# Graph network kernel, placing of edges: the second product of every second set moves from GpSimd to ScalarE

## The chip, the cores and the metric

The kernel runs on one core of one Trainium2 chip. The metric is the device time of one execution in microseconds (us), the median of several runs. The engines of the core run side by side: TensorE (PE, its weight loads as PEld), VectorE (DVE), ScalarE (ACT), GpSimd (POOL), and SyncE (SP), which issues transfers. They wait for each other by semaphores.

## The reference

The reference sends 3125 nodes with 128 features through four graph layers in a row: a two-layer graph transformer with 8 edge types, a GraphSAGE mean, a gated graph network of three rounds, and a two-layer graph attention. All use the same 50000 edges (`src`, `dst`, `edge_type_8`). Cut to its outline:

```python
def reference(x, src, dst, edge_type_8, node_type_8, ...):
    # agg = segment_sum(alpha[..., None] * m, dst, num_segments=n), and the like,
    # in each layer, over the same 50000 edges
    ...
```

The change touches nothing of these layers. It lies in the sorting of the edges ahead of them: edges are put into 416 tiles of 128, so that all edges of a tile have their `dst` in one block of 128 nodes.

## The kernel before

The program is a row of stages. Each is a block of engine programs with a barrier at its end, so a stage starts when all engines have left the one ahead of it. `bucket_edges` is the first long stage. Its first part lays the 50000 edges out as 125 partitions x 400 columns (`EP`, `ET`) and works out for each edge the tile (`tcol`) and the place in it (`pcol16`). Its second part, where the change is, places the edges: from each column of 125 edges, matmuls scatter two values per edge into PSUM banks 0 and 1, 128 places x 416 tiles each. `U` is the edge's node and type in its upper bits plus 1; `W` holds the lower bits and the place of `dst` in its block of nodes.

The 400 columns go in sets of four (`PER`), and a loop iteration holds four sets (`SETS`), each with buffers of its own: 25 iterations, 100 sets. The text below numbers the sets of an iteration 0 to 3 and calls 0 and 2 even, 1 and 3 odd. Each set takes these steps:

- DVE compares the places of four columns with 0..127 in one instruction (L312, `oh_p`, the narrow comparison, 125x512), then the tile of each column with 0..415 (L317, `oh_t`, the wide comparison, 125x416, four instructions). It first waits until TensorE has used the set's buffers of the iteration before (`s_used`).
- ACT multiplies `oh_p` by `U`, column by column (L355, four instructions with a per-partition scale), into `put[:, h, 0]`.
- POOL multiplies `oh_p` by `W`, all four columns in one instruction (L365), into `put[:, h, 1]`.
- PE, column by column, waits for `oh_t`, `U`'s product and `W`'s product, and adds two matmuls of 416 columns into the two banks (L340).

After the loop PE closes the banks with two more matmuls (L344), and DVE copies them (L323, L324). The next stage, `sort_tiles`, begins behind a barrier with L441 on DVE.

The order of the work is that of the code on each engine; nothing is reordered, and the only links are the semaphores.

Of the kernel before, what the change touches and what calls it, by code (L numbers as in the profile page):

```python
# [12 lines left out]
ACT = mybir.ActivationFunctionType  # L13
AX = mybir.AxisListType
ds = bass.ds
# [66 lines left out]
def free(eng, *sems, by=1):  # L82

    for sem in sems:
        eng.sem_inc(sem, by)
# [63 lines left out]
def bucket_edges(nc, k, order, key_d, node_d, type_d, name, refine):  # L149
# [9 lines left out]
    with ExitStack() as ctx:  # L159
        def sb(n, shape, dt):  # L160
            return ctx.enter_context(nc.sbuf_tensor(f"{name}_{n}", shape, dt))

        def sem(n):
            return ctx.enter_context(signal(nc, f"{name}_{n}"))
# [8 lines left out]
        W = sb("W", [EP, ET], F32)  # L173
# [117 lines left out]
        PER, SETS = 4, 4  # L291
        oh_t = sb("oh_t", [EP, SETS, PER, T], F16)
        oh_p = sb("oh_p", [EP, SETS, PER, P], F16)
        put = sb("put", [EP, SETS, 2, PER, P], F16)
        s_oh = [sem(f"s_oh{h}") for h in range(SETS)]
        s_u = [sem(f"s_u{h}") for h in range(SETS)]
        s_w = [sem(f"s_w{h}") for h in range(SETS)]
# [7 lines left out]
        with nc.Block() as block:  # L305
# [22 lines left out]
            @block.tensor  # L328
            def _(pe):
                free(pe, *s_used)  # L330
                for v in range(2):
                    pe.matmul(k.psum[:, v, 0:T], k.zeros16[0:EP, :], k.iota16[0:EP, :], start=True, stop=False)
                with pe.Fori(0, ET // (SETS * PER)) as i:
                    for h in range(SETS):
                        for u in range(PER):
                            pe.wait_ge(s_oh[h], i * (PER + 1) + (u + 2))
                            pe.wait_ge(s_u[h], i * PER + (u + 1))
                            pe.wait_ge(s_w[h], i + 1)
                            for v in range(2):
                                last = pe.matmul(k.psum[:, v, 0:T], put[:, h, v, u, :], oh_t[:, h, u, :],  # L340
                                                 start=False, stop=False)
                        last.then_inc(s_used[h], 1)
                for v in range(2):
                    last = pe.matmul(k.psum[:, v, 0:T], k.zeros16[0:EP, :], k.iota16[0:EP, :], start=False, stop=True)  # L344
                last.then_inc(s_put, 1)

            @block.scalar
            def _(act):
                with act.Fori(0, ET // (SETS * PER)) as i:
                    for h in range(SETS):  # L350
                        act.wait_ge(s_used[h], i + 1)
                        for u in range(PER):
                            act.wait_ge(s_oh[h], i * (PER + 1) + 1)
                            act.nop(nofuse=True)
                            act.activation(put[:, h, 0, u, :], oh_p[:, h, u, :], ACT.Copy,  # L355
                                           scale=U[:, ds(i * (SETS * PER) + (h * PER + u), 1)]).then_inc(s_u[h], 1)

            @block.gpsimd
            def _(pool):
                with pool.Fori(0, ET // (SETS * PER)) as i:  # L360
                    for h in range(SETS):
                        pool.wait_ge(s_used[h], i + 1)
                        pool.wait_ge(s_oh[h], i * (PER + 1) + 1)
                        pool.nop(nofuse=True)
                        pool.tensor_tensor(put[:, h, 1, :, :], oh_p[:, h, :, :],  # L365
                                           over_last(W[:, ds(i * (SETS * PER) + h * PER, PER)], P),
                                           ALU.mult).then_inc(s_w[h], 1)
# [2309 lines left out]
```

## Time and profile before

| | |
|---|---|
| median of 3 runs | 5292.96 us (5291.84 to 5293.22) |
| the profiled execution's own time | 5297.89 us |
| span of the profile, first to last instruction | 5296.1 us |
| busy over the span | PE 73%, DVE 64%, PEld 45%, ACT 27%, POOL 27% |
| granted TensorE clock, mean | 0.794 of full speed |
| the placing stage, first narrow comparison to the end of the last copy | 117.8 to 354.5 us |
| POOL busy in that stage | 115.84 us in 100 instructions |

The profile is one execution. Its busy shares are averages over stages that have different limits; this case is about one stage, some 4.5% of the span, so the timeline of that stage says more than the page. Where the timeline merges equal instructions, "x4" is their count and the second number the time from the first start to the last end. Instructions of one engine overlap by a part of their duration, so the distance from start to start is what one costs in a row of them, and it is shorter than its duration.

### The profile page before, as it was taken

What the parts mean: (1) busy time and instruction counts of PE and PEld (TensorE: products, weight loads), DVE (VectorE), ACT (ScalarE), POOL (GpSimd) and SP (SyncE); (2) the same over time, 40 slices, a digit from 0 to 9 for tenths busy, and PEclk for the clock granted to TensorE, in tenths of its full rate; (3) what the DMA queues carried; (4) which work ended last, traced back from release to release, by engine and by line L of the source; (5) the groups of instructions that cost most, each with busy time, mean ns of one, the idle gap of its engine ahead of it and who ended that gap; (6) DMA issues with size and microseconds to landing.
All of it is one profiled execution on the core that took longest, in us unless ns stands there. A gap on an engine that the chain in (4) does not pass through costs nothing. (4 is left out here: it accounts for less than half of the span.)

```text
span 5296.1 us, 80516 instructions
## 1 busy us (share of the span) xinstructions
PE 3844.8 (73%) x20188; PEld 2391.5 (45%) x20242; DVE 3410.1 (64%) x6968; ACT 1427.3 (27%) x3288; POOL 1425.5 (27%) x1385
## 2 busy tenths in 40 slices
PE   2678788887795666789666667849999377773576
PEld 0335443333344665434555534434444355552465
DVE  8997776766555777764677776740111366667798
ACT  2530000111022333112333313320110255552355
POOL 0430000000006777100777700000000377770000
PEclk7985699998896677789666678979999666666778
DMA  0000201122136666205666607938555355552441
GB/s 5 0 0 0 109 35 67 82 106 103 54 159 197 181 183 182 35 13 213 178 184 181 170 13 237 336 117 290 191 189 197 103 162 157 162 160 47 152 120 52
DMA packets 339212, 678.58 MB, mean 128 GB/s; under 512 B 49532, under 2 KB 239997, under 8 KB 316541
## 3 DMA queue, kind: packets, MB, share of 16 engines
q1 hardware_dynamic: 275421, 498.68, 27.9%
q0 software_dynamic: 63648, 178.14, 12.4%
q8 instruction: 72, 1.18, 0.1%
q14 instruction: 71, 0.58, 0.0%
HBM read 509.90 MB, written 166.75 MB: 128 GB/s over the span
## 5 line engine op out<-in xcount | busy, mean ns | idle before, releaser
L975 POOL DMA_INDIRECT g_e_got<-relation_table,g_e_idx x832 | 808.7, 972 | 722.6 <-issue 687.3
L975 POOL DMA_INDIRECT ga_e_got<-gat_table,ga_e_idx x416 | 470.6, 1131 | 1269.9 <-ACT ga_e_idx L895 1144.1
L1752 PE MATMUL psum<-adj_hot_s,adj_hot_d 128*128 128x512 bf16 (+1 forms) x2860 | 612.7, 373 | 113.7 <-issue 89.8
L1075 PE MATMUL psum<-g_e_wtd,g_e_hot 128*128 128x136 f32 x1664 | 546.0, 433 | 90.5 <-DVE g_e_wtd L1233 89.2
L1752 PEld LDWEIGHTS psum<-adj_hot_s,adj_hot_d 128*128 128x128 bf16 x2912 | 272.0, 101 | 454.8 <-issue 147.2
L1075 PE MATMUL psum<-ga_e_wtd,ga_e_hot 128*128 128x260 f32 x832 | 392.2, 601 | 115.9 <-DVE ga_e_wtd L1233 115.6
L1728 DVE TENSOR_SCALAR adj_hot_s<-adj_wide,adj_node 128x3200 bf16<-128x3200 f16 x416 | 435.7, 1047 | 0.2 <-issue 0.2
L1075 PEld LDWEIGHTS psum<-g_e_wtd,g_e_hot 128*128 128x128 f32 x1664 | 377.7, 283 | 113.4 <-DVE g_acc L1246 49.5
L1027 PE MATMUL psum<-g_q,g_e_hot_q 128*128 x2496 | 379.2, 277 | 63.9 <-DVE g_e_prod L1114 44.7
L2007 PE MATMUL psum<-ggn_adj_buf,ggn_M 128*128 128x512 f32 (+1 forms) x1050 | 403.7, 547 | 2.8 <-PEq L645 2.8
L1027 PEld LDWEIGHTS psum<-g_q,g_e_hot_q 128*128 128x128 bf16 x2496 | 287.8, 127 | 120.6 <-issue 69.3
L901 ACT ACTIVATE g_e_msg<-g_e_got 128x512 f32<-128x512 f32 x208 | 131.0, 630 | 703.5 <-DVE g_e_wtd L1233 642.7
L1114 DVE TENSOR_TENSOR g_e_prod<-g_e_got,psum 128x512 f32<-128x512 f32 x208 | 142.8, 687 | 237.8 <-DMA g_e_got<-relation_table,g_e_idx 237.3
L2007 PEld LDWEIGHTS psum<-ggn_adj_buf,ggn_M 128*128 128x128 f32 x1050 | 188.3, 191 | 218.2 <-issue 218.2
L2451 PE MATMUL psum<-gat_h,gd_w 128*128 128x129 f32 x1250 | 212.8, 334 | 88.1 <-DVE gd_w L2371 84.8
L1769 ACT ACTIVATE adj_cum<-psum 128x1024 f32<-128x1024 f32 (+1 forms) x75 | 74.0, 1060 | 747.2 <-PE psum L1752 747.2
L1406 PE MATMUL psum<-g_p_xm,g_p_w 128*128 128x512 f32 (+1 forms) x672 | 262.2, 554 | 8.5 <-DVE g_p_xm L1466 8.5
L2022 DVE COPY ggn_a_t<-psum 128x512 f32<-128x512 f32 x9 | 6.2, 692 | 400.3 <-PE psum L2007 400.3
L1246 DVE TENSOR_TENSOR g_acc<-g_acc,psum 128x136 f32 x832 | 240.5, 289 | 34.5 <-DVE g_acc L1246 27.9
L1727 DVE TENSOR_SCALAR adj_hot_d<-iota,by_dst_local 128x128 bf16<-128x128 f16 x416 | 105.6, 254 | 218.9 <-PE psum L1752 169.9
L2451 PEld LDWEIGHTS psum<-gat_h,gd_w 128*128 128x128 f32 x1250 | 191.3, 238 | 109.7 <-DVE gd_w L2371 108.1
L1075 PEld LDWEIGHTS psum<-ga_e_wtd,ga_e_hot 128*128 128x128 f32 x832 | 180.9, 267 | 131.1 <-issue 104.5
(493 smaller groups left out, 6860.3 us busy)
## 6 DMA issues: line engine op xcount, KB each, us to landing
ggn_adj_buf<-adjacency_t SPq DMA_DIRECT2D x75, 1600.0 KB, 7.1
relation_table<-g_p_out SPq DMA_DIRECT2D x50, 1024.0 KB, 3.8
adjacency<-adj_cum SPq DMA_DIRECT2D x25, 1600.0 KB, 5.2
gd_ring<-adjacency_t SPq DMA_DIRECT2D x125, 320.0 KB, 3.0
g_e_hot_q<-by_dst_gather SPq DMA_DIRECT2D x208, 128.0 KB, 3.5
g_e_hot<-by_dst_scatter SPq DMA_DIRECT2D x52, 512.0 KB, 4.3
g_e_hot_p<-by_dst_gather SPq DMA_DIRECT2D x208, 128.0 KB
nb_cum<-adjacency SPq DMA_DIRECT2D x25, 1024.0 KB, 12.6
```

The lines of the kernel that those rows point to most:

```text
L901: act.activation(msg[:, b, q, :, :], got[:, q, :, lo:hi], ACT.Copy).then_inc(s_kept[q], 1)
L975: pool.indirect_dma_start(got[:, q, u, :], None, table[:, :], bass.IndirectOffsetOnAxis(ap=idx[:, q, u:u + 1], axis=0)).then_inc(s_got[q], 16)
L1027: last = pe.matmul(k.psum[:, Q_BANK + q % 2, u * qw:(u + 1) * qw], hot_q[:, q, u * P:(u + 1) * P], queries[:, part, ds(tile_of * qw, qw)], ...
L1075: pe.matmul(k.psum[:, SUM_BANK + u, 0:FW], hot[:, b, q * GRP + u, :], wtd[:, q, u, :], start=True, stop=True).then_inc(s_sum[u], 1)
L1114: dve.tensor_tensor(pr, got[:, q, :, 0:D], ps, ALU.mult).then_inc(s_used[q], 1)
L1246: dve.tensor_tensor(to, to, k.psum[:, SUM_BANK + u, 0:FW], ALU.add).then_inc(s_acc[u], 1)
L1406: last = pe.matmul(k.psum[:, b, 0:m], w[:, which, t, :], xm[:, i % 2, at:at + m], start=t == 0, stop=t == types - 1)
L1727: dve.tensor_scalar(hot_d[:, h, u, :], k.iota16[:, 0:P], order.local[:, t], None, ALU.is_equal)
L1728: dve.tensor_scalar(hot_s[:, u % RING, :], wide[:, :], node[:, t], None, ALU.is_equal)\
L1752: last = pe.matmul(k.psum[:, b, 0:n], hot_d[:, h, u, :], hot_s[:, u % RING, at:at + n], start=False, stop=False, skip_group_check=True)
L2007: pe.matmul(k.psum[:, b, 0:n], M[:, j, :], stream.buf[:, q, at:at + n], start=j == 0, stop=j == NT - 1).then_inc(stream.s_used, 1)
L2451: last = pe.matmul(k.psum[:, 2 * (b % 2) + u // 3, (u % 3) * C:(u % 3 + 1) * C], w[:, g % BUF, u * P:(u + 1) * P], h[:, t, 2:D + 3], start ...
```

## The change

In the odd sets the second product (`oh_p` by `W`) is no longer made by POOL but by ACT, in four instructions of one column each, every one behind the first product of the same column. POOL's loop visits the even sets only. PE's wait for `s_w` counts one per set in even sets, as before, and one per column in odd sets.

```diff
@@ -335,7 +335,10 @@
                         for u in range(PER):
                             pe.wait_ge(s_oh[h], i * (PER + 1) + (u + 2))
                             pe.wait_ge(s_u[h], i * PER + (u + 1))
-                            pe.wait_ge(s_w[h], i + 1)
+                            if h % 2 == 0:
+                                pe.wait_ge(s_w[h], i + 1)
+                            else:
+                                pe.wait_ge(s_w[h], i * PER + (u + 1))
                             for v in range(2):
                                 last = pe.matmul(k.psum[:, v, 0:T], put[:, h, v, u, :], oh_t[:, h, u, :],
                                                  start=False, stop=False)
@@ -354,11 +357,14 @@
                             act.nop(nofuse=True)
                             act.activation(put[:, h, 0, u, :], oh_p[:, h, u, :], ACT.Copy,
                                            scale=U[:, ds(i * (SETS * PER) + (h * PER + u), 1)]).then_inc(s_u[h], 1)
+                            if h % 2 == 1:
+                                act.activation(put[:, h, 1, u, :], oh_p[:, h, u, :], ACT.Copy,
+                                               scale=W[:, ds(i * (SETS * PER) + (h * PER + u), 1)]).then_inc(s_w[h], 1)
 
             @block.gpsimd
             def _(pool):
                 with pool.Fori(0, ET // (SETS * PER)) as i:
-                    for h in range(SETS):
+                    for h in range(0, SETS, 2):
                         pool.wait_ge(s_used[h], i + 1)
                         pool.wait_ge(s_oh[h], i * (PER + 1) + 1)
                         pool.nop(nofuse=True)
```

On ACT, set 1 of the loop's body (`bd_` is the stage's prefix of tile names, ISA and REGISTER_ALU rows are address arithmetic and waits of the queue). Before:

```order
L355 ISA
L355 ACTIVATE bd_put<-bd_oh_p,bd_U 125x128
L355 ISA
L355 ACTIVATE bd_put<-bd_oh_p,bd_U 125x128
L355 ISA
L355 ACTIVATE bd_put<-bd_oh_p,bd_U 125x128
L355 ISA
L355 ACTIVATE bd_put<-bd_oh_p,bd_U 125x128
```

The same set on ACT in the changed kernel, its first two columns and the start of the third; L358 is the old L355 and L361 the new line:

```order
L358 ISA
L358 ACTIVATE bd_put<-bd_oh_p,bd_U 125x128
L361 REGISTER_ALU
L361 ACTIVATE bd_put<-bd_oh_p,bd_W 125x128
L358 ISA
L358 ACTIVATE bd_put<-bd_oh_p,bd_U 125x128
L361 REGISTER_ALU
L361 ACTIVATE bd_put<-bd_oh_p,bd_W 125x128
L358 ISA
```

Behind each product with `U` now stands one with `W` and one address step; eight ACTIVATEs in an odd set where there were four, and four as before in an even one.

On POOL, the whole body of the loop before, four sets:

```order
L365 ISA
L365 TENSOR_TENSOR bd_put<-bd_oh_p,bd_W 125x512
L365 ISA
L365 TENSOR_TENSOR bd_put<-bd_oh_p,bd_W 125x512
L365 ISA
L365 TENSOR_TENSOR bd_put<-bd_oh_p,bd_W 125x512
L365 ISA
L365 TENSOR_TENSOR bd_put<-bd_oh_p,bd_W 125x512
L360 REGISTER_ALU
L360 COMPARE_AND_BRANCH
```

And in the changed kernel, sets 0 and 2:

```order
L371 ISA
L371 TENSOR_TENSOR bd_put<-bd_oh_p,bd_W 125x512
L371 ISA
L371 TENSOR_TENSOR bd_put<-bd_oh_p,bd_W 125x512
L366 REGISTER_ALU
L366 COMPARE_AND_BRANCH
```

Two of POOL's four instructions of an iteration are gone, and nothing took their place there. DVE's and PE's instructions are the same and in the same order.

## Rows read from the trace of the kernel before

**Rows 1.** The page: its first line, and slices of 132 us.

```profile
span 5296.1 us, 80516 instructions
...
PE   2678788887795666789666667849999377773576
...
DVE  8997776766555777764677776740111366667798
...
PEclk7985699998896677789666678979999666666778
```

**Rows 2.** Waits of 118 to 353 us: who waited for whom, total us, times, longest.

```profile
POOL bd_put L365 <- DVE bd_oh_t L317: 116.8, 1, 116.8
...
PE psum L340 <- DVE bd_oh_t L317: 57.9, 73, 0.8
POOL bd_put L365 <- DVE bd_oh_p L312: 28.5, 24, 1.2
...
PE psum L340 <- POOL bd_put L365: 17.2, 25, 1.0
```

**Rows 3.** Busy by engine: first sets, the rest of the stage, what follows.

```profile
118.00:124.00 6.00, 4.93 (x15) 1.97 (x16) 6.00 (x14) 3.22 (x11) 2.91 (x3) 0.53 0.00 1
124.00:354.00 230.00, 154.97 (x790) 69.50 (x788) 228.23 (x489) 124.49 (x391) 112.93 (x98) 1.00 0.00 0
354.00:600.00 246.00, 209.52 (x1743) 132.63 (x1743) 190.17 (x167) 9.53 (x52) 0.00 (x0) 0.50 0.12 47
```

**Rows 4.** DVE's timeline, one set and the next one's start: start, us.

```profile
134.17 0.68 DVE L312 TENSOR_TENSOR bd_oh_p<-iota,bd_pcol 125x512 f16<-125x512 f16 x1
134.77 0.31 DVE L317 TENSOR_SCALAR bd_oh_t<-iota,bd_tcol 125x416 f16<-125x416 f16 x1
135.01 0.31 DVE L317 TENSOR_SCALAR bd_oh_t<-iota,bd_tcol 125x416 f16<-125x416 f16 x1
135.25 1.10 DVE L317 TENSOR_SCALAR bd_oh_t<-iota,bd_tcol 125x416 f16<-125x416 f16 x1
136.27 0.32 DVE L317 TENSOR_SCALAR bd_oh_t<-iota,bd_tcol 125x416 f16<-125x416 f16 x1
136.50 0.68 DVE L312 TENSOR_TENSOR bd_oh_p<-iota,bd_pcol 125x512 f16<-125x512 f16 x1
```

**Rows 5.** All wide comparisons of the stage, by line: min/median/max ns.

```profile
L317 DVE TENSOR_SCALAR bd_oh_t<-iota,bd_tcol x400: 310/317/1107, 118.4 to 351.2; 125x416 f16<-125x416 f16 x134
```

**Rows 6.** ACT's and POOL's timeline of the same set.

```profile
135.01 0.40 ACT L355 ACTIVATE bd_put<-bd_oh_p,bd_U 125x128 f16<-125x128 f16 x1 [1.06 <-issue]
135.32 0.39 ACT L355 ACTIVATE bd_put<-bd_oh_p,bd_U 125x128 f16<-125x128 f16 x1
135.61 0.39 ACT L355 ACTIVATE bd_put<-bd_oh_p,bd_U 125x128 f16<-125x128 f16 x1
135.90 0.39 ACT L355 ACTIVATE bd_put<-bd_oh_p,bd_U 125x128 f16<-125x128 f16 x1
...
135.06 1.16 POOL L365 TENSOR_TENSOR bd_put<-bd_oh_p,bd_W 125x512 f16<-125x512 f16 x1 [1.17 <-issue]
```

**Rows 7.** Timeline, first and last narrow comparison of the stage.

```profile
117.80 0.69 DVE L312 TENSOR_TENSOR bd_oh_p<-iota,bd_pcol 125x512 f16<-125x512 f16 x1 [0.81 <-PEq L85]
...
349.06 0.68 DVE L312 TENSOR_TENSOR bd_oh_p<-iota,bd_pcol 125x512 f16<-125x512 f16 x1
```

**Rows 8.** Timeline from the last set to the next stage.

```profile
349.90 1.28 ACT L355 ACTIVATE bd_put<-bd_oh_p,bd_U 125x128 f16<-125x128 f16 x4 [1.06 <-issue]
349.94 1.16 POOL L365 TENSOR_TENSOR bd_put<-bd_oh_p,bd_W 125x512 f16<-125x512 f16 x1 [1.17 <-issue]
...
351.25 1.57 PE L340 MATMUL psum<-bd_oh_t,bd_put 125*128 125x416 f16 x8 [0.77 <-DVE bd_oh_t L317]
...
352.66 0.52 PE L344 MATMUL psum<-iota,zeros 125*128 125x416 f16 x2
...
355.01 0.23 DVE L441 CAST st_ident<-ident 128x128 f16<-128x128 f32 x1 [0.53 <-PEq L305]
```

**Rows 9.** PE at the lower clock in the stage's first sets.

```profile
120.24 0.90 PE L340 MATMUL psum<-bd_oh_t,bd_put 125*128 125x416 f16 x2
120.94 0.55 PE L340 MATMUL psum<-bd_oh_t,bd_put 125*128 125x416 f16 x1
```

## The prediction, made before the changed kernel ran

> **What bounds the kernel now.** I read the page first. Its first line gives the span, and its slices show that the stage of the change lies in slices 0 to 2 (132 us each), where DVE reads 9, 7 and 7 and PE 6, 7 and 8 [rows 1]; no later slice touches the change. Averages over the span say nothing here, so the next view is the table of waits over the stage. POOL waited 116.8 us once for it to begin, so the stage is entered through a barrier, and DVE appears nowhere in that table as the one that waits (the one wait of DVE is the 0.81 us at its start [rows 7]). The waiting is done by PE: 57.9 us for the wide comparisons of DVE, 17.2 us for POOL's product [rows 2]. The table of busy time says the same: from 124 to 354 us DVE is busy 228.23 of 230 us, PE 154.97, ACT 124.49, POOL 112.93 [rows 3]. DVE is the bound. The stage is left through a barrier too: the next stage's first instruction on DVE starts at 355.01 us, behind PE's last matmuls and DVE's two copies [rows 8]. What is taken off DVE here therefore comes off the end of the kernel, one for one, as far as no other engine of the stage takes over.
>
> Then the timeline of one set, instruction by instruction. DVE starts the narrow comparison at 134.17, the wide ones at 134.77, 135.01, 135.25 and 136.27, and the next narrow one at 136.50 [rows 4]. So the narrow one costs a step of 0.60 us, two of the wide ones 0.24, the last 0.23, and the third 1.02. The third does the same work on the same shape; it lasts 1.10 us where its neighbours last 0.31. Over the stage the median of the 400 is 317 ns and the longest 1107 [rows 5], and the long one is the third in every set of the timeline. What is different while it runs is in the timeline of POOL: its product starts at 135.06 and lasts 1.16 us, to 136.22, and the third comparison starts at 135.25, in the middle of it [rows 6]. The surplus is 1.02 - 0.24 = 0.78 us a set. The steady distance of sets is (349.06 - 117.80) / 99 = 2.336 us [rows 7].
>
> **The change, part by part.**
>
> *POOL's product leaves the odd sets.* I take the surplus of 0.78 us as the price of POOL's access to SBUF against DVE's. Without it an odd set costs DVE 0.60 + 3 x 0.24 + 0.23 = 1.55 us, and a pair (even, odd) 2.336 + 1.55 = 3.89 us instead of 4.67. From the first narrow comparison to the last there are 99 steps; 50 begin at an even set, 49 at an odd one. Saved: 49 x 0.78 = 38.2 us. Below, this is bounded by nothing (were the surplus not POOL's); above by the same 0.78, since no other step of the set is longer than its like.
>
> For the mechanism the Trainium skill has a rule (SBUF — State Buffer, section Who interferes with whom): VectorE in a two-port mode and GpSimd share a pair of ports, whoever comes first holds it for the whole instruction, and the other stands still until then. The trace agrees in kind: the third comparison starts inside POOL's 1.16 us and gets long. It agrees less in size: by the rule its work could begin only at 136.22, and it ended at 136.35, which leaves 0.13 us for a comparison whose neighbours take 0.31. Priced as the full overlap, 136.22 - 135.25 = 0.97 us a set, the rule would make 49 x 0.97 = 47.5 us and a time near 5245.6; I go by the measured step.
>
> *Four more products on ACT in each odd set.* ACT's starts are 135.01, 135.32, 135.61, 135.90 [rows 6]: a step of 0.31 behind an idle engine, then 0.29, although each lasts 0.39. The new ones have the same shape, the same kind of scale operand and the same input, so they take the same step; the address arithmetic between them is done by the queue ahead of the engine. A pair then costs ACT 0.31 + 11 x 0.29 = 3.50 us against DVE's 3.89. That is covered, with 0.39 us to spare in each pair; ACT would become the bound if its mean step rose above 3.89 / 12 = 0.324 us. What gets late is worked out in one pair, from the start of its even set: ACT starts 0.84 us behind a narrow comparison (135.01 - 134.17). The odd narrow comparison starts at 2.34, ACT's eight run from 3.18 to 5.5. The next even set's `oh_p` is ready at 3.89 + 0.84 = 4.73, so ACT begins it 0.8 us late, at 5.5, and is through with it at 6.7. The next odd set wants ACT at 3.89 + 3.18 = 7.07, so the lateness does not add up.
>
> *PE.* PE takes an odd set column by column behind ACT's second product, two matmuls every 0.58 us, and is done about 6.0 us behind the pair's start. A matmul's step at full clock is (1.57 - 0.34) / 7 = 0.175 us [rows 8], 1.40 us a set and 2.8 us a pair, under 3.89. DVE comes back to an odd set's buffers two pairs (7.8 us) behind its own start there, at 10.1; PE let them go at 6.1. So neither DVE nor ACT meets a wait on `s_used`. In the first 6 us the granted clock is mostly the lower one, 0.53 on the mean [rows 3], and a matmul's step is (120.94 - 120.24) / 2 = 0.35 us [rows 9]; the four buffers took that up before, and take it up now, as PE asks at most 2.8 us a set there for two or three sets.
>
> *POOL* keeps the even sets at the same distance behind the narrow comparison (0.89 us), so those cost DVE what they did.
>
> *The tail.* The last set is an odd one, and here ACT's eight lie bare. Before: POOL's product ended 2.05 us behind the last narrow comparison (349.94 + 1.16 - 349.06), PE's first matmul was there at 2.19, and its closing ones at 3.60 [rows 7, 8]. After: ACT's last product starts at 0.84 + 0.31 + 6 x 0.29 = 2.89 and ends at 3.28, PE's last column follows 0.14 us behind it and takes 0.35, so the closing matmuls come at 3.77. Cost: 0.2 us.
>
> Sum: 38.2 - 0.2 = 38.0 us. Against the profiled execution's own span, 5296.1 - 38.0 = 5258.1, with some 1.8 us around it (5297.9). The median of the runs shown is 4.9 us below the profiled time, and the saving is the same there: 5292.96 - 38.0 = 5255.0 us, 0.7% less. A change of 0.2% (10.6 us) is about what a measurement of this kernel can tell from none.
>
> What is not in the sum: later stages. Their code and data are unchanged, but the granted clock changes level in them many times, and a start 38 us earlier moves those edges against the work. The runs before spread by 1.4 us with all that in them, so I allow 4 us either way. The stage right behind ran at the lower level from its start (0.50 from 354 to 600 us [rows 3]) and should do so again.
>
> **The rivals.**
>
> *ACT becomes the bound.* If its instructions did not overlap when they come eight in a row, or the second scale cost more, the step would lie between 0.29 and the full 0.39 us. At 0.39 a pair costs 12 x 0.39 = 4.68 us, as much as before: 5293, no change. At 0.34 it is 4.08, and the saving 49 x 0.59 = 29: 5264. For it: nothing in the trace shows eight in a row. Against it: within four the step is 0.29 already at the second and does not grow. The Trainium skill (ScalarE: Activation LUTs, section Rules for kernel authors) says that multiplications belong on VectorE rather than ScalarE; by the rows ACT's share still fits under DVE's. Chance 0.06, most of it partial.
>
> *The long comparison is not POOL's doing.* No row shows a set without POOL; the surplus could hang on the set itself (its third instruction, a write into buffers). Then DVE keeps 2.336 us a set, and the time is 5293. Against it: the same instruction with the same operands stands beside it in the first, second and fourth place and lasts 0.31. Chance 0.04.
>
> *The clock falls, and it is slower.* PE's work would be cut into pairs of matmuls with short pauses in odd sets. If the granted clock were at the lower level through the stage, PE would need 8 x 0.35 = 2.8 us a set, 280 us in all instead of 233.6, and be the bound: +46 us, 5339. It decides from the share x of low clock at which 3.89 + x (5.6 - 3.89) reaches 4.67: x = 0.46. Against it: the clock stayed at the upper level from 124 to 354 us with pauses of 0.77 us in each set [rows 3, 8], and PE's load rises from 1.40 in 2.336 us to 2.8 in 3.89. Chance 0.02.
>
> *Something later moves by more than I allow*, up or down: 0.02.
>
> **How the numbers follow.** The forecast has 0.86, and the time is its: 5255. Its own range is 5250 to 5260; taking in the partly bound ACT (a step of 0.335, 4.02 us a pair, gives 5261) and a few us of edges moving gives 5248 to 5263, with about 0.12 outside. Faster by over 0.2%: 0.86 + most of the partial case and half of the last = 0.93. Within 0.2%: 0.04, from the long comparison that stays and the full ACT bound. Slower: 0.03, from the clock and the rest.
>
> **What would show it.** In the timeline of DVE the third wide comparison of odd sets lasts 0.31 us, that of even sets still 1.10; narrow comparisons stand 2.34 and 1.55 us apart in turn. POOL has 50 products. ACT shows 600 products in the stage with a step of 0.29, and a pause of about 0.4 us a pair. The table of waits still has no DVE that waits, PE's wait for POOL shrinks and a wait for ACT's product takes its place. The stage is about 198 us long. It would be wrong if DVE appears as waiting for `s_used`, if ACT shows no pause, or if the clock in the stage is below 1.00.

## The result, and the profile after

The changed kernel takes 5239.46 us (median of 4, 5239.13 to 5240.89), beside 5292.4 us for the kernel before on the same chip (4 runs, 5288.99 to 5293.22): a ratio of 0.9904, with an interval of 0.9892 to 0.9917. The forecast was 5255.0 with a range down to 5248. The kernel is 52.9 us faster where 38.0 were expected. The direction was right, and 15 us came from somewhere that the sum did not hold.

First the stage that the change touches. The page of after, first line, then the busy times from 124 to 315 us (busy us of PE, PEld, DVE, ACT and POOL, each with its count, then granted clock, DMA share, GB/s):

```profile
span 5239.1 us, 80766 instructions
```

```profile
124.00:315.00 191.00, 170.92 (x789) 59.83 (x787) 188.30 (x487) 176.41 (x586) 55.44 (x48) 1.00 0.00 0
```

DVE is still busy all the time (188.3 of 191 us); ACT went from 54% [rows 3] to 92%, POOL from 49% to 29%, and the clock stayed at its upper level. Next the timeline of DVE, an odd set and then an even one (start, duration):

```profile
135.63 0.68 DVE L312 TENSOR_TENSOR bd_oh_p<-iota,bd_pcol 125x512 f16<-125x512 f16 x1
136.23 1.03 DVE L317 TENSOR_SCALAR bd_oh_t<-iota,bd_tcol 125x416 f16<-125x416 f16 x4
137.18 0.68 DVE L312 TENSOR_TENSOR bd_oh_p<-iota,bd_pcol 125x512 f16<-125x512 f16 x1
137.78 1.81 DVE L317 TENSOR_SCALAR bd_oh_t<-iota,bd_tcol 125x416 f16<-125x416 f16 x4
...
139.52 0.68 DVE L312 TENSOR_TENSOR bd_oh_p<-iota,bd_pcol 125x512 f16<-125x512 f16 x1
```

The odd set takes 137.18 - 135.63 = 1.55 us, its four wide comparisons 1.03 together; the even one 139.52 - 137.18 = 2.34, its four 1.81, as in [rows 4]. The surplus is 0.78 us, and it is gone exactly where POOL's product is gone. ACT's and POOL's timeline of the same stretch:

```profile
136.47 0.40 ACT L358 ACTIVATE bd_put<-bd_oh_p,bd_U 125x128 f16<-125x128 f16 x1 [0.28 <-issue]
136.78 0.39 ACT L361 ACTIVATE bd_put<-bd_oh_p,bd_W 125x128 f16<-125x128 f16 x1
137.07 0.39 ACT L358 ACTIVATE bd_put<-bd_oh_p,bd_U 125x128 f16<-125x128 f16 x1
...
138.07 1.16 POOL L371 TENSOR_TENSOR bd_put<-bd_oh_p,bd_W 125x512 f16<-125x512 f16 x1 [2.73 <-issue]
```

ACT's steps are 0.31 and then 0.29 us, eight in a row as four in a row [rows 6], and it rests 0.28 us once a pair. PE, its weight loads and POOL wait so from 118 to 316 us (us in total, times, longest):

```profile
PEld psum L343 <- issue: 76.4, 198, 0.5
...
POOL bd_put L371 <- DVE bd_oh_p L312: 65.8, 24, 2.7
PEld psum L343 <- DVE bd_oh_t L317: 21.3, 52, 0.6
PEld psum L343 <- POOL bd_put L371: 15.8, 25, 1.7
...
PEld psum L343 <- ACT bd_put L358: 2.9, 15, 0.2
...
PE psum L343 <- POOL bd_put L371: 1.0, 1, 1.0
```

Inside the loop DVE waits for nobody. The first and the last narrow comparison, PE's closing matmuls and the next stage's first instruction answer to [rows 7, 8]:

```profile
117.72 0.69 DVE L312 TENSOR_TENSOR bd_oh_p<-iota,bd_pcol 125x512 f16<-125x512 f16 x1 [0.81 <-PEq L85]
```

```profile
310.62 0.68 DVE L312 TENSOR_TENSOR bd_oh_p<-iota,bd_pcol 125x512 f16<-125x512 f16 x1
...
314.40 0.51 PE L347 MATMUL psum<-iota,zeros 125*128 125x416 f16 x2
...
316.74 0.23 DVE L447 CAST st_ident<-ident 128x128 f16<-128x128 f32 x1 [0.52 <-PEq L305]
```

First to last: 192.90 us instead of 231.26, so 38.36 saved. Closing matmuls 3.78 us behind the last narrow comparison instead of 3.60. The next stage starts 38.27 us earlier. Up to here the profile is the predicted one to a few tenths of a microsecond.

Then the rest of the span, stage by stage. One stage that the change does not touch has another length: the edge stage of the attention layer (names `ga_e_...`). In it POOL gathers one row for each edge with an indirect DMA, 16 in a round, 26 rounds; DVE weights what was gathered, 1024 columns at a time (`weigh`, L1239 after, L1233 before); ACT, among much else, copies running peaks out (`ga_peaks`, L926 and L920), eight in a group. The first and the last gather, before and then after:

```profile
4183.82 0.94 POOL L975 DMA_INDIRECT ga_e_got<-gat_table,ga_e_idx  x1 [1143.50 <-ACT ga_e_idx L895]
...
4779.86 0.95 POOL L975 DMA_INDIRECT ga_e_got<-gat_table,ga_e_idx  x1 [0.30 <-issue]
```

```profile
4138.99 0.94 POOL L981 DMA_INDIRECT ga_e_got<-gat_table,ga_e_idx  x1 [1139.98 <-ACT ga_e_idx L901]
...
4721.06 0.95 POOL L981 DMA_INDIRECT ga_e_got<-gat_table,ga_e_idx  x1 [0.30 <-issue]
```

From the first start to the last end that is 597.0 us before and 583.0 after: 14.0 us. With the 38.3 of the placing stage it makes 52.3 us, beside 52.9 between the medians. The two profiled executions are 57.0 us apart (5296.1 and 5239.1); of the other 4.7 us, 6.6 lie between the two stages, less 1.8 behind them. The groups of POOL's instructions (count, then busy us and mean ns of one, then idle time before them by releaser), before and after:

```profile
L975 POOL DMA_INDIRECT ga_e_got<-gat_table,ga_e_idx x416 | 470.6, 1131 | 1269.9 <-ACT ga_e_idx L895 1144.1 <-issue 125.2 <-ACT ga_e_msg L901 0.6
```

```profile
L981 POOL DMA_INDIRECT ga_e_got<-gat_table,ga_e_idx x416 | 456.6, 1098 | 1266.4 <-ACT ga_e_idx L901 1140.3 <-issue 122.1 <-ACT ga_e_msg L907 4.0
```

The 14.0 us are in the gathers' own durations: 470.6 - 456.6. Most last 0.95 us in both kernels, some up to 2.0; over 1.3 us last 83 before and 69 after. So on balance 14 gathers fewer are about 1 us too long. Why, the experiments had to say.

### The profile page after: what moved, and what is told of

Its sections match the earlier page's. It is cut to its first block and busy times, and to the rows that moved or that the text cites. A ratio compares the mean times of both kernels' runs of the same rounds, so it can differ in the third digit from the quotient of the medians.

```text
span 5239.1 us, 80766 instructions
## 1 busy us (share of the span) xinstructions
PE 3834.5 (73%) x20188; PEld 2355.7 (45%) x20242; DVE 3369.8 (64%) x6968; ACT 1480.5 (28%) x3488; POOL 1354.3 (26%) x1335
## 5 line engine op out<-in xcount | busy, mean ns | idle before, releaser
L981 POOL DMA_INDIRECT ga_e_got<-gat_table,ga_e_idx x416 | 456.6, 1098 | 1266.4 <-ACT ga_e_idx L901 1140.3
L1081 PE MATMUL psum<-g_e_wtd,g_e_hot 128*128 128x136 f32 x1664 | 530.7, 421 | 93.8 <-DVE g_e_wtd L1239 90.4
L1081 PE MATMUL psum<-ga_e_wtd,ga_e_hot 128*128 128x260 f32 x832 | 387.9, 595 | 110.7 <-DVE ga_e_wtd L1239 110.5
L1081 PEld LDWEIGHTS psum<-g_e_wtd,g_e_hot 128*128 128x128 f32 x1664 | 363.5, 273 | 120.1 <-DVE g_acc L1252 54.7
L1071 PE MATMUL psum<-g_e_top,g_e_hot_p 128*128 128x16 bf16 x832 | 54.3, 175 | 264.1 <-DVE g_e_diff L1231 143.6
```

The source lines that it names most:

```text
L981: pool.indirect_dma_start(got[:, q, u, :], None, table[:, :], bass.IndirectOffsetOnAxis(ap=idx[:, q, u:u + 1], axis=0)).then_inc(s_got[q], 16)
L1081: pe.matmul(k.psum[:, SUM_BANK + u, 0:FW], hot[:, b, q * GRP + u, :], wtd[:, q, u, :], start=True, stop=True).then_inc(s_sum[u], 1)
```

## The experiments

Two questions. Is the 0.78 us a set really POOL's? And what shortens a stage 3.8 ms later, on a program whose code there is the same? My first theories on the second: it hangs on the time at which the stage is reached; or on what POOL did before; or on where ACT's program lies, since the change puts 16 instructions more into it (8 products and 8 of address arithmetic). In what follows "placing" is the time from the first narrow comparison to the start of the next stage's L447, or what stands in its place, and "edge stage" the time from its first gather to the end of its last. Intervals (95%) are of the ratio to the kernel before, which ran beside each experiment. Its single times lie up to 14 us apart (5284.39 to 5298.61 in the 13 beside e9 to e12), so the length of a stage in the profile says more than the time of one run. The length of a stage is from one profiled execution of each kernel.

### Later by a pause, or the same time with dead work

**e1_pause**: the changed kernel, with a pause of DVE behind the stage.

```diff
+                c.enter(0, 2)
+                with dve.Fori(0, 29) as i:
+                    c.offset = i * 2
+                    for v in range(2):
+                        c.link(dve.tensor_copy(k.pair[:, :, v], k.psum[:, v, 0:T]))
+                c.leave(29)
```

> The changed kernel with a pause of about 38 us on DVE at the end of the placing stage (29 times the two copies of the PSUM banks that stand there anyway), so that all later stages start as late as before the change; ACT's and POOL's instructions are those of the changed kernel. The attention layer's edge stage took 597.0 us before the change and 583.0 after. Theory T, that this gain hangs on the time at which the stage is reached: it takes 597 again, and the kernel about 5239.5 + 38 + 14 = 5291 us. Theory L, that it hangs on the instructions ahead of it on ACT or POOL: it stays 583, and the kernel takes about 5277 us. Theory J, that each execution settles one way or the other by chance: times of single executions lie at both.

Measured: 5284.23 us (10 runs), interval 0.9982 to 1.0001. The pause came out at 48 us, not 38, as a copy costs a step of 0.83 us with its loop. Placing 247.1 us, so the next stage starts about 10 us later than before. The edge stage starts at 4182.5 us, within 1.3 us of where it started in before (4183.8; 4139.0 in after), and still lasts 582.2. The time at which the stage is reached is not the cause.

**e2_dead**: the kernel before, in which ACT makes the product with the second value in odd sets too, into a buffer that nothing reads; POOL still makes the real one. (PE also waits once in each odd set until these products are through, which the lines below leave out.)

```diff
+                            if h % 2 == 1:
+                                last = act.activation(dead[:, h, u, :], oh_p[:, h, u, :], ACT.Copy,
+                                                      scale=W[:, ds(i * (SETS * PER) + (h * PER + u), 1)])
```

> The kernel before, in which ACT also makes the second product in the odd sets, but into a buffer that nobody reads; POOL still makes all of them, and its result is used. ACT has the same number of rows as in the changed kernel, POOL those of before. Placing stage: POOL's product stands in every set, so DVE stays at 2.336 us a set and the stage at about 236.7 us; if ACT's load were what costs, it would be longer. ACT has 12 products in 4.67 us, 3.5 us of work. Attention edge stage: theory T gives 597 us and 5292 in all; theory L, if ACT's rows are what matters, 583 and about 5278; if POOL's, 597 and 5292.

Measured: 5270.71 us, interval 0.9956 to 0.9975. Placing 237.4 us, as before (237.2): ACT's extra products take nothing and give nothing there, and the 38 us come from POOL's product alone. But the edge stage lasts 582.3 us. Dead work on ACT, 3.8 ms ahead of it, makes the kernel about 20 us faster (13 to 23 by the interval), and 14.7 of that is the edge stage.

### How much ACT can carry, and POOL's program

**e3_all_act**: ACT makes both products in every set; POOL's block is gone.

```diff
-                            if h % 2 == 1:
+                            if True:
```

> The changed kernel with the second product of the even sets on ACT too, eight products in every set and none on POOL. DVE alone would need 1.55 us a set. With ACT's step of 0.29 us, eight cost 2.33 us a set and ACT is the bound: the stage takes 100 x 2.33 + some 4 = 237 us, as before the change, and DVE appears as waiting for PE's release. If ACT's products did not overlap (0.39), it would be 3.1 us a set, 312 us. Kernel: 5292 us with the attention edge stage at 597, 5278 with it at 583 (theory L), for theory T 5292.

Measured: 5289.0 us, interval 0.9988 to 1.0007. Placing 237.4, edge stage 595.2. The rival "ACT is the bound" is seen here; its row of busy times from 124 to 340 us, and the wait of DVE in the same stretch:

```profile
124.00:340.00 216.00, 188.51 (x744) 47.57 (x741) 153.58 (x469) 216.00 (x742) 0.00 (x0) 1.00 0.00 0
```

```profile
DVE bd_oh_p L312 <- PE psum L340: 62.4, 91, 0.7
```

ACT is busy 216.00 of 216 us, and DVE waits 91 times for buffers. With no POOL the gain is lost to ACT: the alternation of the change is what lets ACT carry the rest.

**e4_pool_pad**: the changed kernel, with four more instructions in POOL's program.

```diff
+                for n in range(4):
+                    pool.memset(wl[:, n:n + 1], 0)
```

> The changed kernel with four one-column memsets on POOL behind its loop in the placing stage, while POOL waits for the barrier anyway: POOL has as many rows as before the change, at no time. Placing stage as changed, 197.5 us. Attention edge stage: theory T 583 us, kernel 5239.5; theory L by POOL's rows 597 us and 5253; theory L by ACT's rows 583 us and 5239.5.

Measured: 5237.61 us, interval 0.9886 to 0.9919; placing 199.1, edge stage 582.4. POOL's program is not what matters.

**e5_mix**: POOL makes nothing. ACT makes the second product of columns 0 and 1, DVE that of columns 2 and 3 in one instruction with the comparison.

```diff
+                            if u >= 2:
+                                dve.tensor_scalar(put[:, h, 1, u, :], k.iota16[0:EP, 0:P], pcolf[:, t], W[:, t],
+                                                  ALU.is_equal, ALU.mult).then_inc(s_oh[h], 1)
```

> No product on POOL at all: of the second product ACT makes columns 0 and 1 of every set, and DVE makes columns 2 and 3 by itself, comparison and product in one instruction of 128 columns. ACT then has six products a set, 6 x 0.29 = 1.75 us, and DVE its 1.55 us plus two short instructions of 0.12 to 0.2 us each, 1.8 to 1.95 us a set: DVE stays the bound, and the placing stage takes 185 to 199 us, 0 to 14 us less than in the changed kernel. No wide comparison is long any more. If the long comparison had another cause than POOL it would stay, at 2.3 us or more a set. Attention edge stage: ACT has as many rows as the changed kernel, so theory L gives 583 us. Kernel 5226 to 5240 us.

Measured: 5237.52 us, interval 0.9884 to 0.9917. Placing 203.6 us, where the expectation had 185 to 199. A miss, and the timeline of DVE says why:

```profile
141.12 0.32 DVE L320 TENSOR_SCALAR bd_put<-iota,bd_pcolf,bd_W 125x128 f16<-125x128 f16 x1
141.34 0.33 DVE L322 TENSOR_SCALAR bd_oh_t<-iota,bd_tcol 125x416 f16<-125x416 f16 x1
141.58 0.32 DVE L320 TENSOR_SCALAR bd_put<-iota,bd_pcolf,bd_W 125x128 f16<-125x128 f16 x1
141.80 0.33 DVE L322 TENSOR_SCALAR bd_oh_t<-iota,bd_tcol 125x416 f16<-125x416 f16 x1
142.04 0.69 DVE L314 TENSOR_TENSOR bd_oh_p<-iota,bd_pcol 125x512 f16<-125x512 f16 x1
```

The instruction on 128 columns, which compares and multiplies, costs a step of 0.22 us, nearly as much as the one on 416 (0.24). But no comparison is long: without POOL's product the 0.78 us surplus is gone from every set. Its edge stage lasts 579.2 us, with 62 gathers over 1.3 us; the 3 to 4 us below the others with 16 more on ACT are not explained.

### Where ACT's program lies

Instructions that do nothing useful, at the end of ACT's first part of the program, far ahead of the stage of the change. The number after the name is how many.

```diff
+                    for n in range(16):
+                        act.activation(pad[:, n:n + 1], k.ones[0:1, 0:1], ACT.Copy)
```

> The kernel before with 16 one-element copies on ACT ahead of the placing stage, while ACT waits some 70 us for DVE: ACT's code behind them lies 16 instructions later, as in the changed kernel, and nothing takes longer. Placing stage 237 us as before. Theory L (ACT's rows): attention edge stage 583 us instead of 597, adjacency stage 986 instead of 992, kernel near 5271 us. If it was something else in the dead products of the experiment before: 597, 992 and 5291.

> The same with 32 copies. The kernel with all second products on ACT had 32 rows more than the one before, and its attention edge stage took 595.2 us and its adjacency stage 990.7. Theory L, that the shift of ACT's code decides: 595 to 597 and 991 again, kernel near 5290 us. If any added row helped: 583 and 5271.

> The changed kernel with 16 such copies on ACT, 32 rows more than before the change in all. Placing stage 199 us as in the changed kernel. Theory L: the attention edge stage goes back to 595 to 597 us and the adjacency stage to 991, and the kernel takes 5253 to 5258 us, which is what the placing stage alone gives. If the gain belongs to the moved products: 583 and 5239.

> The kernel before with 8 copies on ACT instead of 16. If ACT's pause sits at a fixed place of its code store, it moves by 8 instructions against the program. The pause of 0.3 us inside the peaks group (8 pairs of an address step and a copy) should then stand at another place: 4 copies earlier or later, or outside the group. The edge stage takes 582 us if it still falls ahead of the weights of that round, 596 if it does not.

> With 24 copies. As with 8: the pause moves by 8 instructions against the run with 16. Edge stage 582 us if it falls between the peaks group's start and the weights, 596 otherwise.

Measured (e14 to e16 are one run each):

| kernel | more on ACT than before | placing | edge stage | gathers over 1.3 us | time | interval |
|---|---|---|---|---|---|---|
| before | 0 | 237.2 | 597.0 | 83 | 5292.4 | |
| e14_before_8 | 8 | 237.3 | 596.8 | 82 | 5291.48 | |
| e6_before_16 | 16 | 237.2 | 582.0 | 66 | 5274.34 | 0.9954 to 0.9979 |
| after | 16 | 199.0 | 583.0 | 69 | 5239.46 | 0.9892 to 0.9917 |
| e15_before_24 | 24 | 237.2 | 596.0 | 83 | 5294.52 | |
| e7_before_32 | 32 | 237.3 | 596.5 | 83 | 5290.01 | 0.9989 to 1.0008 |
| e8_after_16 | 32 | 199.1 | 596.0 | 82 | 5253.19 | 0.9914 to 0.9948 |
| e16_before_144 | 144 | 237.2 | 583.3 | 69 | 5276.46 | |

The edge stage has two lengths, and the number of instructions on ACT ahead of it picks one: 16 and 144 the short one, 0, 8, 24 and 32 the long one. The kernels above agree: e1, e2 and e4 have 16 more and 582.2 to 582.4 us, e3_all_act has 32 more and 595.2. The buffer that the copies write is the same one in e6, e7, e14 and e15, so it is not what decides. 144 is 16 + 128, so the choice may come back after 128; that was seen once. e8_after_16 is the change with the other length: 5253.19 us, 36.9 below the kernel before on its chip, which is close to the 38 us of the placing stage alone, and lies beside the forecast of 5255.0. The expectations for e6 to e8 also spoke of the adjacency stage, which I took for a second thing moved by the code. From the next stage's first instruction to the last one that works on the adjacency matrix it is 989.0 us in before and 985.8 in after, but 985.1 in e7 (32 more), 983.3 in e8 and 988.7 in e13_best below. It follows no count, and that reading fell.

What ACT does otherwise shows in its waits, the same row in after and in e6_before_16:

```profile
ACT ga_peaks L926 <- ACT ga_peaks L926: 3.2, 13, 0.4
```

```profile
ACT ga_peaks L923 <- ACT ga_peaks L923: 3.2, 13, 0.4
```

Within a group of eight copies ACT pauses longer than usual, 13 times, once for two rounds. Between two copies it is idle for 0.12 us as a rule; in a pause for 0.40 and 0.42 us the first two times, and for 0.21 to 0.25 us the other eleven. What comes behind is later by about 0.3 us twice, and by about 0.1 us otherwise. (The expectations below speak of a pause of 0.3 us throughout; that is the size of the first two.) e16 has the row too (3.0, 13, 0.4), and e1, e2, e4 and e5 have it with 3.2, 13, 0.4. In the kernels with the long stage the row stands for 3 pauses at most (before 0.4 us in 1, e14 0.8 in 3, e15 0.5 in 2), and e3, e7 and e8 have none. What a pause does to POOL is seen in the timeline around one group of copies, first in after:

```profile
4241.60 1.18 ACT L926 ACTIVATE ga_peaks<-ga_e_runs 128x4 f32 x4
...
4243.20 1.20 ACT L926 ACTIVATE ga_peaks<-ga_e_runs 128x4 f32 x4 [0.42 <-ACT ga_peaks L926]
...
4244.63 0.32 ACT L951 ACTIVATE ga_e_wtd<-ga_e_below,ones 128x16 f32<-128x16 f32 x1
4244.76 0.95 POOL L981 DMA_INDIRECT ga_e_got<-gat_table,ga_e_idx  x1 [0.30 <-issue]
...
4244.99 1.23 DVE L1239 TENSOR_TENSOR ga_e_wtd<-ga_e_msg,ga_e_wtd 128x1024 f32<-128x1024 f32 x1 [2.12 <-ACT ga_e_wtd L951]
```

and in e8_after_16, where there is none:

```profile
4239.05 2.50 ACT L929 ACTIVATE ga_peaks<-ga_e_runs 128x4 f32 x8
...
4241.78 0.32 ACT L954 ACTIVATE ga_e_wtd<-ga_e_below,ones 128x16 f32<-128x16 f32 x1
...
4242.14 1.23 DVE L1242 TENSOR_TENSOR ga_e_wtd<-ga_e_msg,ga_e_wtd 128x1024 f32<-128x1024 f32 x1 [1.83 <-ACT ga_e_wtd L954]
4242.23 1.95 POOL L984 DMA_INDIRECT ga_e_got<-gat_table,ga_e_idx  x1 [0.30 <-issue]
```

Counted from the first copy, POOL's gather begins at 3.16 us in the one and 3.18 in the other. ACT's weights come at 3.03 and 2.73, so DVE's weighting begins at 3.39 and 3.09: behind the gather, or 0.09 ahead of it. Where the gather began first it lasts 0.95 us. Where the weighting began first, 1.95. The pause makes DVE late, and late is good here. One of the shorter pauses does the same; after, two rounds later:

```profile
4287.40 1.18 ACT L926 ACTIVATE ga_peaks<-ga_e_runs 128x4 f32 x4
...
4288.80 1.20 ACT L926 ACTIVATE ga_peaks<-ga_e_runs 128x4 f32 x4 [0.22 <-ACT ga_peaks L926]
...
4290.56 0.94 POOL L981 DMA_INDIRECT ga_e_got<-gat_table,ga_e_idx  x1 [0.30 <-issue]
4290.58 1.23 DVE L1239 TENSOR_TENSOR ga_e_wtd<-ga_e_msg,ga_e_wtd 128x1024 f32<-128x1024 f32 x1 [1.93 <-ACT ga_e_wtd L951]
```

Gather at 3.16 us again, weighting at 3.18 instead of 3.09: 0.02 behind is enough.

All gathers of the stage bear this out. In before each of the 83 long ones began 0.06 to 0.73 us behind the start of a weighting that was still running, and each ended 0.81 to 0.83 us behind that weighting's end. None of the 323 that began with no weighting running lasted over 0.96 us. In rounds of even number (from 0) the same places are long in before and after, 46 gathers. In those of odd number, the ones behind a pause, the first and the fourth gather were long 22 times and are so never in after; the eighth was long 3 times and is not; the fifth, once before, is long 12 times. That is 37 before and 23 after, which is the whole of the 14.

### The collision itself

If the gathers are long because a weighting of 1.22 us stands in their way, a weighting in pieces must shorten them, and the pause must stop mattering. The weighting in 4 pieces, on after (e9_split4) and on before (e11_before_split4), and in 2 on after (e10_split2):

```diff
+                        parts = 4 if score != "dot" else 1
+                        n = GRP * heads // parts
+                        for j in range(0, GRP * heads, n):
+                            last = dve.tensor_tensor(to[:, j:j + n, 0:hw], of[:, j:j + n, :],
+                                                     to[:, j:j + n, hw:HW].to_broadcast([P, n, hw]), ALU.mult)
+                        last.then_inc(s_wtd[q], 1)
```

> The changed kernel, in whose attention edge stage DVE's weighting product of 1024 columns (1.22 us) is four products of 256 columns, one behind the other, nothing else changed. Theory C: in that stage a gather on POOL lasts 0.946 us, or about 1.95 where DVE's weighting has begun just before it, since POOL then stands until DVE's instruction is through; 69 of 416 were long, and POOL is what the stage waits for. With pieces of about 0.3 us POOL stands 0.3 us at most if it gets in between two pieces: no gather over 1.3 us, and the stage falls from 583 to about 416 x 1.251 = 520 plus 20 to 30 us, 540 to 550, kernel near 5200 us. If POOL doesn't get in between the pieces, the gathers stay at 1.95 and the stage at 583 or a little more. If theory C is wrong and the 0.3 us pause on ACT acts in another way: 583.

> The same with two pieces of 512 columns, about 0.65 us each. Theory C, with POOL getting in between: gathers up to 1.5 us instead of 1.95, the stage between 550 and 570 us, kernel 5207 to 5227. Otherwise 583.

> The kernel before with four pieces: ACT's code lies where it lay before the change, without the 0.3 us pause inside the group of peaks. If the two paces of the stage (597 and 583 us) come from who begins first, DVE's long product or POOL's gather, the difference is gone with the long product: the stage takes within 3 us of what it takes in the changed kernel with four pieces, and the kernel 38 us more than that one. If the pause helps by itself, it stays 10 to 15 us longer.

Measured: e9 5244.47 us (0.9893 to 0.9926), e10 5227.69 (0.9864 to 0.9897), e11 5277.8 (0.9969 to 0.9988). The gathers of e9, e10 and e11:

```profile
L981 POOL DMA_INDIRECT ga_e_got<-gat_table,ga_e_idx x416 | 398.9, 959 | 1325.8 <-ACT ga_e_idx L901 1209.2 <-issue 114.8 <-ACT ga_e_msg L907 1.8
```

```profile
L981 POOL DMA_INDIRECT ga_e_got<-gat_table,ga_e_idx x416 | 421.7, 1014 | 1292.6 <-ACT ga_e_idx L901 1163.1 <-issue 129.5
```

```profile
L975 POOL DMA_INDIRECT ga_e_got<-gat_table,ga_e_idx x416 | 398.5, 958 | 1322.7 <-ACT ga_e_idx L895 1204.5 <-issue 117.0 <-ACT ga_e_msg L901 1.2
```

With four pieces no gather is over 1.3 us, and the mean is 0.96. e11 has the pause of before (0.4 us, once), e9 that of after (3.2, 13 times), and their edge stages last 581.5 and 583.1 us: once the long collisions are gone, the pause is worth nothing. That fits the chain. Alone it would not settle it, since POOL now waits more for ACT, which could hide a difference; with the gathers counted one by one above, it does. The size was a miss: for e9 I expected 540 to 550 us. POOL lost 57.7 us of work and got 59.4 us more idle time, and its waits for ACT's indices grew by more than that (1209.2 us instead of 1140.3; 1140 of either is the wait for the stage to begin). DVE paid too: the four pieces last 0.42 us each and start 0.34 apart, so a weighting takes 1.43 us instead of 1.22. With two pieces (a piece 0.69 us, a weighting 1.29) 49 gathers are over 1.3 us, but none over about 1.5; POOL's waits grow less, and the stage is shorter, 572.2 us, just over the 550 to 570 expected. What bounds the stage in e9, past POOL's waits, I did not follow.

### A version faster than both

**e12_split_three**: four pieces, and in even sets POOL makes columns 0 to 2 only, ACT column 3. **e13_best**: the same with two pieces.

```diff
-                        pool.tensor_tensor(put[:, h, 1, :, :], oh_p[:, h, :, :],
-                                           over_last(W[:, ds(i * (SETS * PER) + h * PER, PER)], P),
+                        pool.tensor_tensor(put[:, h, 1, 0:3, :], oh_p[:, h, 0:3, :],
+                                           over_last(W[:, ds(i * (SETS * PER) + h * PER, 3)], P),
```

> The changed kernel with four pieces, and in the placing stage POOL makes three columns of the second product in even sets (384 columns instead of 512) and ACT the fourth. ACT then has 13 products a pair, 13 x 0.29 = 3.8 us, DVE 3.89 less a quarter of the wait of 0.78 to 1.0, 3.65 to 3.7 us: ACT becomes the bound at 3.8, the placing stage 50 x 3.8 + 4 = 194 to 196 us against 199. Kernel 3 to 5 us under the one with four pieces.

> The changed kernel with both edits that gained: two pieces for DVE's weighting in the attention edge stage (572 us there instead of 583), and in the placing stage POOL with three columns in even sets and ACT with the fourth (194.2 us instead of 199.0). The stages are apart, so the gains should add: 5227.7 - 4.8 = 5223 us. ACT's code lies 4 instructions later than with two pieces alone, which can move the pause on ACT and cost up to 10 us.

POOL's product in e12:

```profile
L378 POOL TENSOR_TENSOR bd_put<-bd_oh_p,bd_W 125x384 f16<-125x384 f16 x50 | 47.0, 941 | 253.1 <-DVE bd_oh_p L313 128.2 <-DVE bd_oh_t L318 116.8 <-issue 8.2
```

It lasts 0.94 us instead of 1.15, and the placing stage 194.2 us instead of 199.1. From 124 to 300 us ACT is busy 176.00 of 176 us and DVE 174.89, and DVE waits for nobody in the loop: ACT sets the pace, as expected, and falls behind within the buffers. DVE needs only 3.67 us a pair, and the rest shows at the end, where DVE waits 6.2 us for PE before it copies (2.7 in after). e12 takes 5233.78 us (0.9877 to 0.9910), e13 5220.66 (4 runs, 5216.33 to 5227.79; 0.9849 to 0.9882). Both have only 0.8 us of pauses, in 3; in e13 46 gathers are over 1.3 us and the edge stage lasts 570.8. e13 has the lowest median of all; its interval overlaps that of e10_split2, and what sets it apart are the 4.8 us of the placing stage.

## Why the prediction was right about the placing stage and wrong in the total

**The bound.** DVE with a barrier on either side: right, though the first line that it was read from was misread. In [rows 1] slices 0 to 2 are 8, 9 and 9 for DVE and 2, 6 and 7 for PE, not 9, 7, 7 and 6, 7, 8. The bound rests on [rows 2, 3], which were read rightly. What came off DVE, 38.36 us, came off the start of the next stage, 38.27.

**The price of POOL's product**, 49 x 0.78: right. Measured 38.36 / 49 = 0.783. e2_dead shows that ACT's products alone change nothing here, e5_mix that without POOL no comparison is long. The price by the full overlap, 0.97 us a set (SBUF — State Buffer, section Who interferes with whom, in the Trainium skill), would have saved 47.5 us in this stage; the sets after show 0.78. That its time of 5245.6 is nearer to the result than mine is chance: the stage did not save it.

**ACT's step**, 0.31 and then 0.29: right, eight in a row too, and twelve a pair fit. The pause that I announced as about 0.4 us shows as 0.28, since the row counts it from an end and I had counted from steps (3.89 - 3.50 = 0.39). e3_all_act shows the limit on which the rival rested: with 16 products a pair ACT is the bound.

**PE, POOL, tail.** PE's first matmuls fit under DVE, the clock was at its upper level, the tail cost 3.78 - 3.60 = 0.18 where I had 0.2. Of PE's wait for ACT's product I said that it takes the place of that for POOL. The wait for POOL shrank: from 17.2 us [rows 2] to 1.0 for the matmuls, and for the weight loads from 27.9, in this row of before, to 15.8:

```profile
PEld psum L340 <- POOL bd_put L365: 27.9, 25, 1.7
```

ACT is named with 2.9 us for the weight loads and 1.0 for the matmuls. What grew is their waiting without a named releaser, 16.4 us in 31 times before and 76.4 in 198 after. That may be the wait for ACT's product, but no row says so.

**The step that failed** is "what is not in the sum: later stages", with its allowance of 4 us either way. I looked there at the granted clock alone, and argued from unchanged code and data. The edge stage of the attention layer moved by 14.0 us, against an allowance of 4. It was not the clock and not the earlier start (e1_pause), but the 16 instructions that the change puts into ACT's program: they shift a pause of ACT into a group of copies, which makes what follows late by 0.1 us, twice by 0.3. DVE's weighting then comes behind POOL's gather and not ahead of it, and on balance 14 gathers of 416 are not stretched by 1 us. The same happens to the kernel before with 16 idle instructions (e6_before_16, edge stage 582.0 us), and not with 8, 24 or 32. The 1.4 us by which the three runs before spread said nothing on it: they were all runs of one program, and all had the same layout. Nor could three runs size an allowance: later single times of that program lie up to 14 us apart. The rival "something later moves by more than I allow" had 0.02; it should have had a good deal more.

## What to carry to other kernels

Read the price of a collision between two engines off the step between instructions, not off the overlap; here it held to 0.01 us a set. Code added to an engine's program moves everything behind it: before an unexpected gain or loss in an untouched stage is explained by the change, pad the same engine of the kernel before with as many idle instructions, and see whether it comes too. Where an engine's instruction is sometimes twice as long as usual, look what began just ahead of it on the neighbour; cutting that one in two made the stage 10.8 us shorter here, and what a lucky pause gives can go with the next edit.

## What the runs showed of the hardware that was not expected

- An indirect gather of POOL that lasts 0.95 us lasts 1.95 when DVE's weighting (two inputs, 1.23 us) has begun 0.09 us before it; it ends some 0.82 us behind the weighting, for every lead from 0.06 to 0.73 us. Begun behind the gather's start, be it by 0.02 or 0.23 us, the weighting leaves it at 0.95, and hardly lasts longer itself (1.22 to 1.25 us). The Trainium skill (SBUF — State Buffer, section Who interferes with whom) says that VectorE with two inputs in SBUF contends with a GpSimd instruction that reads SBUF, and that the shared ports are an exclusive lock, the order of issue deciding who blocks. It also infers that a tensor_tensor of VectorE does not stall GpSimd's making of descriptors, since that needs the write side of the pair; here 83 of 416 gathers of before were stretched by a product of this kind, and the measurement decides. If a gather 0.09 us behind stood still for all of the weighting, it would last 1.23 - 0.09 + 0.95 = 2.09 us; measured 1.95. The other way round the weighting should have waited 0.72 us and lasted that much more, and it lasted 1.23. With pieces of 0.42 us no gather was over 1.3 us (longest 1.20), with pieces of 0.69 none over 1.5.
- 16 instructions more on ACT, whatever they do, changed the length of a stage 3.8 ms later by 14 us (597.0 to 583.0, 597.0 to 582.0); 8, 24 and 32 did not, 144 did.
- An instruction of DVE on 128 columns (comparison and product) costs a step of 0.22 us, one on 416 (comparison alone) 0.24.
